# Ten steps in place of fourteen in a written-out self-attention: narrow key tiles in one bank, values in one piece, maxima as one stream

## The chip, the core and the metric

The kernel runs on one core of one Trainium2 chip. Its time is the device time of one launch in microseconds (us). TensorE (PE) multiplies matrices and loads its weights on a second track (PEld), VectorE (DVE) and ScalarE (ACT) read what TensorE leaves in PSUM, GpSimd (POOL) copies and clears, and SyncE (SP) issues most of the transfers (DMA).

## What is computed

The program is a small decoder of two layers for 4 sequences of 1024 tokens of 256 numbers: linear attention, a cross-attention, a routed feed-forward, then the self-attention that is changed here, a second cross-attention and a quantized feed-forward. The self-attention has 16 heads of 16 numbers. A global token is set ahead of the 1024 others, so there are 1025 keys, and a query sees the keys of its own block of 64 and of all earlier blocks:

```python
xg = jnp.concatenate([g, x], axis=1)                      # N = S + 1
blk = jnp.arange(N) // BLOCK_SIZE                         # 64
mask = blk[:, None] >= blk[None, :]
attn = jnp.einsum('bhqd,bhkd->bhqk', q, k) * scale
attn = jnp.where(mask[None, None], attn, -jnp.inf)
attn = jax.nn.softmax(attn, axis=-1)
```

## The kernel before

`self_attention` works in 16 turns of four heads each (four sequences, four groups of heads). Queries and keys lie in SBUF as `sl_qs` and `sl_ks`, split into bf16 parts that are stacked over the rows of the array, with mask rows beside them; one further row of `sl_qs`, the shift row, takes the negated maximum of each query, so that a score comes out of TensorE with its maximum already subtracted.

A turn has three kinds of TensorE work. **Maxima** (`maximum`, L2172): for a tile of 128 queries, scores against all the keys that it sees, two heads side by side on half of the array's rows, into one of two buffers `ps_m`; VectorE reduces each such unit to its maximum (L2154). There are 27 units in a turn, 26 wide ones of 192 to 512 keys and one for the last key alone. After the last one VectorE joins the parts (L2156), TensorE turns the result (`turn_neg`, L2183), VectorE copies it to `negT` (L2160), and SP sends it in two transfers into the shift row (`neg_back_in`, L2075). **Scores** (`scores`, L2188): one key tile of 128 keys against up to 512 queries, into one of three banks of `ps_x`; ScalarE takes the exponential of each (L2135) into `pT`, which is doubled by steps. **Values** (`values`, L2202): the four heads' `pT` against the values, in four strips of 32 columns of the array, summed over the steps of one half of the queries in the one bank `ps_o`, which ScalarE copies out at the end of each half (`copy_out`, L2120).

The turn's steps go over the halves of the queries (the late half first) and over the key tiles: widths 512, 512, 512, 512, 512, 385, 257, 129, 1 and then 512, 385, 257, 129, 1, which is 14 steps. TensorE's order is written out by hand in `pieces`: scores of heads 0 and 1 of a step, the first half of the columns of the values of the step before, scores of heads 2 and 3, the second half of those values. The first step of each half has its values in one piece. Between the pieces stand the units of the maxima of the next turn, dealt out by `m_until` so that they end at 0.9 of the turn's work; `turn_neg` follows one piece later. `maximum` waits until VectorE has reduced the unit two before, `scores` until the bank of three heads before has been read, the first piece of `values` until all four exponentials of its step are done. A turn begins with waits for the shift row (`neg_back`), the values (`v_done`, copied by GpSimd) and the next turn's loads. The first 12 turns run in a loop of three iterations of four turns on every engine (`turns`, L2067), the last four are written out.

SP's order in a turn is: `neg_back_in` for the next turn, the stores of this turn (8 transfers), the loads for the turn four later (26 transfers). The tiles are filled for the first time in the stage ahead, `self_attention_inputs`, where GpSimd clears `sl_vin` and SP writes the mask rows (`masks`).

Of the kernel before, what the change touches and what calls it, by code (L numbers as in the profile page):

```python
# [1744 lines left out]
class AttentionTiles:  # L1745
# [12 lines left out]
    def __init__(self, nc, ctx, q_parts, k_parts, v, mask_q, mask_k):  # L1758
# [3 lines left out]
        self.ks = ctx.enter_context(nc.sbuf_tensor("sl_ks", [P, R, R, N1 + 3], BF16))  # L1762
# [18 lines left out]
    def masks(self, sp):  # L1781
        n, at = self.NBLK, self.LEAD * HD
        for s in range(self.R):
# [9 lines left out]
    def loads(self, sp, b, s, start=False):  # L1793
# [6 lines left out]
        if start:  # L1800
            sp.wait_ge(self.zeroed, 1)
# [4 lines left out]
def self_attention_inputs(nc, x, global_token, w_q, w_k, w_v, q_parts, k_parts, v, ident, tiles):  # L1806
# [3 lines left out]
    with ExitStack() as ctx:  # L1810
# [66 lines left out]
        def _(pool):  # L1877
            pool.memset(tiles.vin[:], 0.0).then_inc(tiles.zeroed, 1)
# [108 lines left out]
def self_attention(nc, tiles, oT, sums, ident):  # L1987
# [5 lines left out]

    with ExitStack() as ctx:
# [8 lines left out]
        neg3 = pl.sb("neg3", [P, 3, 2, 2, CH])  # L2003
# [17 lines left out]
        NR = NM + 1  # L2021

        steps = []
        for h in (1, 0):
            for c in range(KT):
                lo, hi = max(0, c * P - 1, h * 512), (h + 1) * 512
                if lo < hi:
                    steps.append((h, c, lo, hi))
        NX = len(steps)
        first_of = {h: min(k for k, u in enumerate(steps) if u[0] == h) for h in range(2)}  # L2030
        last_of = {h: max(k for k, u in enumerate(steps) if u[0] == h) for h in range(2)}
        LONE = last_of[1]
        x_after = [sum(1 if k == LONE else R for k in range(K)) for K in range(NX + 1)]
        NXU = x_after[NX]

        pieces = []
        for k, (h, c, lo, hi) in enumerate(steps):
            w = steps[k - 1][3] - steps[k - 1][2] if k else 0
            cut = w // 2 if w > 128 and k - 1 not in first_of.values() else 0
            values_of = [("values", k - 1, (0, cut), 4 * cut)] if cut else []  # L2040
            rest_of = [("values", k - 1, (cut, w), 4 * (w - cut))] if w else []
            if k == LONE:
                pieces += [("scores", k, 0, 4)] + values_of + rest_of
            else:
                pieces += [("scores", k, 0, hi - lo), ("scores", k, 1, hi - lo)] + values_of
                pieces += [("scores", k, 2, hi - lo), ("scores", k, 3, hi - lo)] + rest_of

        work = [piece[3] + 120 for piece in pieces]
        m_work = [hi - lo + 120 for q, t, z, lo, hi in m_units]
        m_until = []  # L2050
        for i in range(len(work)):
            share = sum(work[:i + 1]) / (sum(work) * SPREAD) * sum(m_work)
            m_until.append(NM if share >= sum(m_work) else sum(1 for m in range(NM) if sum(m_work[:m + 1]) <= share))
        turn_neg_at = min(i for i, m in enumerate(m_until) if m == NM) + NEG_AFTER
# [12 lines left out]
        def turns(eng, body):  # L2067

            with eng.Fori(0, B - 1) as b:
                for s in range(R):  # L2070
                    body(b * R + s, b, s, False)
            for s in range(R):
                body((B - 1) * R + s, B - 1, s, True)

        def neg_back_in(sp, n_copied, s, k):  # L2075

            sp.wait_ge(m_done, 1 + n_copied * NR)
            for r in range(2):
# [40 lines left out]
        def _(act):  # L2119
# [20 lines left out]
            for p in range(2):  # L2140
                act.sem_inc(stored[p], n_stores)
# [413 lines left out]
```

## Time and profile before

| what | value |
|---|---|
| median of 3 runs | 2280.61 us (2280.45 to 2284.24) |
| profiled execution | 2278.89 us, of it 2277.1 us from the first to the last instruction |
| mean granted clock | 0.861 |
| TensorE busy | 1869.3 us, 82% of the span, 11856 matmuls |
| VectorE, ScalarE, GpSimd busy | 1326.8, 881.6, 547.3 us |
| exponentials L2135 | 832, 348.3 us |
| reductions L2154 | 416, 386.5 us |
| values L2213 | 3072 matmuls, 215.9 us |

The clock is the share of 2.4 GHz that TensorE was granted; it has two levels, 1.2 and 2.4 GHz. Matmuls overlap, so the time of one is best read from its start to the start of the next. A row of a timeline may stand for several instructions of one kind in a row (x2: two of them).

### The profile page before, as it was taken

The numbers are of one execution on the slowest core, as the hardware profiler recorded it, in microseconds if no ns is written. First come the engines' busy times: TensorE is split into PE (matmuls) and PEld (weight loads), VectorE is DVE, ScalarE is ACT, GpSimd is POOL, SyncE is SP. The second block draws the span as 40 slices with busy tenths as digits, with TensorE's granted clock in tenths as the row PEclk, the third lists the DMA queues.
The fourth block names the chain that finished last, engine by engine and source line by source line (L and its number), as shares of the span: only waits on it lengthen the run. The fifth ranks groups of instructions, "written<-read, shape, count | busy, mean of one in ns | idle before, by whom it ended". The sixth has DMA issues, their size and how long they took to land. (4 is left out here: it accounts for less than half of the span.)

```text
span 2277.1 us, 36335 instructions
## 1 busy us (share of the span) xinstructions
PE 1869.3 (82%) x11856; PEld 1158.0 (51%) x11856; DVE 1326.8 (58%) x2185; ACT 881.6 (39%) x1846; POOL 547.3 (24%) x490
## 2 busy tenths in 40 slices
PE   7986888679999999949589899899995747776597
PEld 4544555368778888836222222222322434444486
DVE  2345788645634446745567676666751546888344
ACT  1101433256324443212156666666662004333243
POOL 0002655400470005742100000000001216666000
PEclk7766999789999999979779898888986669988799
DMA  2214232142543333557732223232102330110211
GB/s 81 83 59 131 63 102 91 59 148 79 185 158 111 105 105 114 158 112 225 185 78 64 65 51 69 47 73 47 39 12 80 113 103 24 42 42 19 87 65 56
DMA packets 197874, 201.18 MB, mean 88 GB/s; under 512 B 45579, under 2 KB 172384, under 8 KB 197440
## 3 DMA queue, kind: packets, MB, share of 16 engines
q1 hardware_dynamic: 187584, 172.64, 26.9%
q0 software_dynamic: 6656, 16.80, 2.3%
q10 hardware_dynamic: 3456, 9.44, 1.3%
q8 instruction: 103, 1.69, 0.3%
q14 instruction: 75, 0.61, 0.1%
HBM read 121.98 MB, written 76.69 MB: 87 GB/s over the span
## 5 line engine op out<-in xcount | busy, mean ns | idle before, releaser
L2154 DVE TENSOR_REDUCE sa_neg<-sa_ps_m 128x2 f32<-128x576 f32 (+7 forms) x416 | 386.5, 966 | 164.9 <-PE sa_ps_m L2179 162.1
L2135 ACT ACTIVATE sa_pT<-sa_ps_x 128x512 f32<-128x512 f32 (+4 forms) x832 | 348.3, 471 | 212.3 <-PE sa_ps_x L2199 203.7
L2199 PE MATMUL sa_ps_x<-sl_qs,sl_ks 113*128 113x512 bf16 (+9 forms) x832 | 246.2, 359 | 25.1 <-ACT sa_pT L2135 9.2
L2213 PE MATMUL sa_ps_o<-sa_pT,sa_v 128*32 128x256 f32 (+9 forms) x3072 | 215.9, 358 | 1.3 <-ACT sa_pT L2135 0.3
L2179 PE MATMUL sa_ps_m<-sl_ks,sl_qs 64*128 64x288 bf16 (+8 forms) x896 | 151.1, 345 | 39.6 <-DMA sa_ident<-in_ident 20.4
L2179 PEld LDWEIGHTS sa_ps_m<-sl_ks,sl_qs 64*128 64x128 bf16 x896 | 41.2, 94 | 221.3 <-DVE sa_neg L2154 124.0
L2199 PEld LDWEIGHTS sa_ps_x<-sl_qs,sl_ks 113*128 113x128 bf16 (+1 forms) x832 | 61.7, 99 | 146.0 <-ACT sa_pT L2135 85.6
L2115 POOL COPY sa_v<-sl_vin 128x576 f32<-128x576 f32 x16 | 10.7, 666 | 473.6 <-DMA sl_vin<-values 472.9
L1468 PE MATMUL ff_ps_h<-ff_xS_high,ff_w_high 128*128 128x512 f32 x256 | 104.6, 409 | 9.6 <-DVE ff_xS_low L1220 9.5
L1083 POOL DMA_INDIRECT sorted_in<-ff_xr,ff_slot x64 | 68.4, 1068 | 155.9 <-DVE ff_slot L1292 133.8
L1468 PE MATMUL ff_ps_h<-ff_xS_low,ff_w_high 128*128 128x512 f32 x256 | 103.1, 403 | 0.0
L1468 PE MATMUL ff_ps_h<-ff_xS_high,ff_w_low 128*128 128x512 f32 x256 | 102.8, 401 | 0.0
L1091 POOL DMA_INDIRECT ff_late<-sorted_out,ff_slot x44 | 46.0, 1046 | 205.0 <-DMA sorted_out<-ff_late 192.9
L2213 PEld LDWEIGHTS sa_ps_o<-sa_pT,sa_v 128*32 128x32 f32 (+1 forms) x3072 | 63.5, 113 | 60.3 <-issue 47.9
L1385 DVE TENSOR_TENSOR ff_silu<-ff_silu,ff_ps_h 128x256 f32<-128x256 f32 x71 | 29.9, 421 | 104.3 <-ACT ff_silu L1189 104.3
L642 ACT ACTIVATE xa_e<-xa_e 128x1024 f32<-128x1024 f32 x32 | 33.8, 1057 | 134.4 <-POOL xa_e L581 134.4
L642 ACT ACTIVATE xb_e<-xb_e 128x1024 f32<-128x1024 f32 x32 | 33.8, 1057 | 127.4 <-POOL xb_e L581 127.4
L581 POOL TENSOR_TENSOR xa_e<-xa_e,xa_top 128x1024 f32<-128x1024 f32 x32 | 60.8, 1901 | 83.9 <-DVE xa_top L730 83.9
L1481 PE MATMUL ff_ps_y<-ff_w_high,ff_hS_high 128*128 128x256 f32 x256 | 74.8, 292 | 6.7 <-DVE ff_hS_low L1347 6.6
L1156 ACT ACTIVATE ff_hS_high<-ff_silu 128x512 fp32r<-128x512 f32 x64 | 40.4, 632 | 102.1 <-DVE ff_silu L1342 76.4
L581 POOL TENSOR_TENSOR xb_e<-xb_e,xb_top 128x1024 f32<-128x1024 f32 x32 | 61.1, 1910 | 77.7 <-DVE xb_top L730 77.7
L791 PE MATMUL xb_ps_t<-xb_ident,xb_e 128*128 128x128 f32 x256 | 41.4, 313 | 42.6 <-POOL xb_e L573 42.6
(321 smaller groups left out, 4251.1 us busy)
## 6 DMA issues: line engine op xcount, KB each, us to landing
sl_ks<-keys SPq DMA_DIRECT2D x192, 64.1 KB
sl_qs<-queries SPq DMA_DIRECT2D x192, 64.0 KB
sorted_in<-xa_zero SPq DMA_DIRECT2D x8, 1152.0 KB
ff_late<-sorted_in SPq DMA_DIRECT2D x71, 128.0 KB, 2.2
sorted_out<-ff_late SPq DMA_DIRECT2D x71, 128.0 KB, 1.7
ff_xr<-rows SPq DMA_DIRECT2D x16, 512.0 KB, 5.4
ff_late<-in_ff_up ACTq DMA_DIRECT2D x12, 512.0 KB, 4.2
queries<-si_parts SPq DMA_DIRECT2D x24, 256.0 KB
```

The costliest lines, as they stand in the source:

```text
L581: pool.tensor_tensor(e[:, s], e[:, s], top[:, s].to_broadcast([P, NH, S2]), ALU.subtract).then_inc(shifted, 1)
L642: act.activation(e[:, s], e[:, s], ACT.Exp).then_inc(exped, 1)
L791: last = pe.transpose(ps_t[:, r, u * P:(u + 1) * P], e[:, s, 8 * r + 2 * u:8 * r + 2 * u + 2], idn[:])
L1083: pool.indirect_dma_start(xs, bass.IndirectOffsetOnAxis(slot[:, j, n:n + 1], 0), xr[:, g % 2, t], None).then_inc(scattered[g % 2], 16)
L1091: pool.indirect_dma_start(back[c % 3][:, t, j], None, ys, bass.IndirectOffsetOnAxis(slot[:, j, n:n + 1], 0)).then_inc(gathered[c % 3], 16)
L1468: last = pe.matmul(ps_h[n % 2][:, m], w12[a][:, i, k, m * HID + c * P:m * HID + (c + 1) * P], xS[b][:, k], start=k == 0 and s == 0, stop=k ...
L1481: last = pe.matmul(ps_y[t // 2][:, (t % 2) * D:(t % 2 + 1) * D], hS[b][:, n % 2, t * P:(t + 1) * P], w3[a][:, i, c], start=u == 0 and t % ...
L2135: act.activation(pT[:, k % 2, g, 0:hi - lo], ps_x[:, (x_after[k] + g) % NB_X, 0:hi - lo], ACT.Exp, scale=0.25).then_inc(exped, 1)
L2154: dve.tensor_reduce(neg3[:, z, :, q, t], buf[:, :, 0:hi - lo], axis=AX.X, op=ALU.max, negate=True).then_inc(m_done, 1)
L2179: last = pe.matmul(ps_m[i % 2][:, g // 2, a:a + hi - lo], qs[rows, s, g, t * P:(t + 1) * P], ks[rows, s, g, lo:hi], start=True, stop=True)
L2199: last = pe.matmul(to[:, 0:hi - lo], ks[rows, s, g, c * P:(c + 1) * P], qs[rows, s, g, lo:hi], start=True, stop=True)
L2213: last = pe.matmul(ps_o[32 * g:32 * g + 32, 512 - w + a:512 - w + z], v4[0:rows, s, c, g], pT[0:rows, k % 2, g, a:z], start=k == first_of[ ...
```

## The change

The narrow key tiles of a half (widths 257, 129 and 1) become one step: their scores lie side by side in one bank (387 columns), one exponential reads all of it, and the values follow in three parts. The last key's tile is taken as a full tile of 128, for which `sl_ks` is made 1152 columns long and its end is cleared by GpSimd ahead of the mask rows. A turn then has 10 steps, of widths 512, 512, 512, 512, 512, 385, 387, 512, 385, 387.

TensorE's order in a step is: scores of heads 0 and 1, the whole values of the step before, a gap for maxima, scores of heads 2 and 3, a second gap. The values of a turn's last step stand in the first step of the next turn. The 27 units are taken from the widest tile down, counted through over all turns, and each has a due place: the last is due at 0.66 of the turn. Worked out from the lists in the diff, the eight widest units of turn n+2 (512, 512, 512, 512, 480, 480, 480, 480) stand in gaps 12 to 19 of turn n, one in each; the 19 others of turn n+1 in gaps 0 to 12: one each in gaps 0, 1, 2, 4, 6, 9 and 10, two each in gaps 3, 5, 7, 8, 11 and 12 (gap 12 has a third, the first of the eight); `turn_neg` stands in gap 14. Gaps 2k and 2k+1 belong to step k. Ahead of turn 0 come all 27 units of turn 0 and the eight of turn 1.

On ScalarE the copies of `ps_o` move behind the third exponential of the first step of the next half. `neg3` is doubled. The loops are gone: all 16 turns are written out on all engines, with constants in the waits. The core of the diff (added lines; what they replace stands above):

```diff
-        self.ks = ctx.enter_context(nc.sbuf_tensor("sl_ks", [P, R, R, N1 + 3], BF16))
+        self.ks = ctx.enter_context(nc.sbuf_tensor("sl_ks", [P, R, R, S + P], BF16))
...
+        sp.wait_ge(self.zeroed, 1)
...
-            sp.wait_ge(self.zeroed, 1)
+            sp.wait_ge(self.zeroed, 2)
...
+            pool.memset(tiles.ks[:, :, :, S:], 0.0).then_inc(tiles.zeroed, 1)
             pool.memset(tiles.vin[:], 0.0).then_inc(tiles.zeroed, 1)
...
-        neg3 = pl.sb("neg3", [P, 3, 2, 2, CH])
+        neg3 = pl.sb("neg3", [P, 2, 3, 2, 2, CH])
...
-        SPREAD, NEG_AFTER = 0.9, 1
+        steps = []
+        for h in (1, 0):
+            side = []
+            for c in range(KT):
+                lo, hi = max(0, c * P - 1, h * 512), (h + 1) * 512
+                if lo < hi and hi - lo > 257:
+                    steps.append((h, [(c, lo, hi, 0)]))
+                elif lo < hi:
+                    side.append((c, lo, hi, sum(z - a for _, a, z, _ in side)))
+            steps.append((h, side))
+        NX = len(steps)
+        widths = [sum(hi - lo for _, lo, hi, _ in parts) for _, parts in steps]
+        first_of = {h: min(k for k, u in enumerate(steps) if u[0] == h) for h in range(2)}
+        last_of = {h: max(k for k, u in enumerate(steps) if u[0] == h) for h in range(2)}
 
         m_units = []
-        for t in range(CH):
+        for t in reversed(range(CH)):
             w = min(P * t + 192, S)
             cuts = (0, w) if w <= 512 else (0, w // 2, w)
             m_units += [(q, t, z, cuts[z], cuts[z + 1]) for z in range(len(cuts) - 1) for q in range(2)]
         m_units.append((None, CH - 1, 2, S, N1))
         NM = len(m_units)
...
+        NG_M = 2 * NX
+        m_work = [2 * (hi - lo) + 120 for _, _, _, lo, hi in m_units]
+        gap_ends = [sum(w + 240 for w in widths[:j // 2]) + (widths[j // 2] + 240) * (0.45 if j % 2 == 0 else 0.95) for j in range(NG_M)]
+        whole, READY = sum(w + 240 for w in widths), 0.66
+        due = [(READY - sum(m_work[i:]) / sum(m_work)) * whole for i in range(NM)]
+        LEAD = sum(1 for d in due if d < 0)
+
+        def gap_of(d):
+            return min(j for j in range(NG_M) if gap_ends[j] >= d)
+        next_units = [[i for i in range(LEAD, NM) if gap_of(due[i]) == j] for j in range(NG_M)]
+        lead_units = [[i for i in range(LEAD) if gap_of(due[i] + whole) == j] for j in range(NG_M)]
+        turn_gap = max(j for j in range(NG_M) if next_units[j]) + 2
+
+        unit_at, turn_at, count = {}, {}, 0
+        for i in range(NM):
+            unit_at[0, i], count = count, count + 1
+        turn_at[0], count = count, count + 1
+        for i in range(LEAD):
+            unit_at[1, i], count = count, count + 1
+        for n in range(NT - 1):
+            for j in range(NG_M):
+                for i in next_units[j]:
+                    unit_at[n + 1, i], count = count, count + 1
+                if j == turn_gap:
+                    turn_at[n + 1], count = count, count + 1
+                for i in lead_units[j] if n + 2 < NT else ():
+                    unit_at[n + 2, i], count = count, count + 1
...
-            neg_back_in(sp, 1, 0, 0)
+            neg_back_in(0)
...
+            for n in range(NT):
+                b, s = n // R, n % R
+                if n + 1 < NT:
+                    neg_back_in(n + 1)
                 sp.wait_ge(o_copied, 1 + n * 2 + 2)
...
             for p in range(2):
-                sp.wait_ge(stored[p], 1 + n_stores * (NT // 2) + n_stores)
+                sp.wait_ge(stored[p], 1 + n_stores * (NT // 2))
...
-            def turn(n, b, s, tail):
-                pool.wait_ge(loaded[s], n_masks + b * n_loads + n_loads)
-                pl.settle(pool)
-                pool.tensor_copy(v4[:, s, :, :, 0:HD], vin[:, s]).then_inc(v_done, 1)
-            turns(pool, turn)
+            for n in range(NT):
+                pool.wait_ge(loaded[n % R], n_masks + (n // R + 1) * n_loads)
+                pool.tensor_copy(v4[:, n % R, :, :, 0:HD], vin[:, n % R]).then_inc(v_done, 1)
...
+            def copy_out(n, h):
+                act.wait_ge(pv_done, 1 + n * NX + last_of[h] + 1)
+                if n >= 2:
+                    act.wait_ge(stored[n % 2], 1 + n // 2 * n_stores)
+                act.activation(o4[:, n % 2, h], ps_o[:], ACT.Copy).then_inc(o_copied, 1)
+
+            for n in range(NT):
+                for k in range(NX):
+                    done = n * NX + k
+                    if done >= 2:
+                        act.wait_ge(pv_done, 1 + done - 1)
+                    for g in range(R):
+                        u = done * R + g
+                        act.wait_ge(x_ready, 1 + u + 1)
+                        act.activation(pT[:, k % 2, g, 0:widths[k]], ps_x[:, u % NB_X, 0:widths[k]], ACT.Exp, scale=0.25).then_inc(exped, 1)
+                        if g == 2 and k == first_of[0]:
+                            copy_out(n, 1)
+                        if g == 2 and k == first_of[1] and n:
+                            copy_out(n - 1, 0)
+            copy_out(NT - 1, 0)
...
+            def maximum(n, i):
+                q, t, z, lo, hi = m_units[i]
+                at = unit_at[n, i]
+                dve.wait_ge(m_ready, 1 + at + 1)
+                if q is None:
+                    dve.tensor_reduce(neg3[:, n % 2, z, :, :, t], ps_m[at % 2][:, :, 0:2, None], axis=AX.X, op=ALU.max, negate=True).then_inc(m_done, 1)
+                else:
+                    dve.tensor_reduce(neg3[:, n % 2, z, :, q, t], ps_m[at % 2][:, :, 0:hi - lo], axis=AX.X, op=ALU.max, negate=True).then_inc(m_done, 1)
+                if i == NM - 1:
+                    dve.wait_ge(m_done, 1 + at + 1)
+                    dve.tensor_reduce(neg[:].rearrange("p g t -> p (g t)"), neg3[:, n % 2].rearrange("p z r q t -> p (r q t) z"), axis=AX.X,
+                                      op=ALU.min).then_inc(neg_done, 1)
+
+            def copy_turned(n):
+                dve.wait_ge(m_ready, 1 + turn_at[n] + 1)
+                if n >= 2:
+                    dve.wait_ge(neg_back[n % 2], 1 + n // 2 * 32)
+                dve.tensor_copy(negT[:, n % 2], ps_m[turn_at[n] % 2][0:R * CH, 0, 0:P]).then_inc(m_done, 1)
+
+            for i in range(NM):
+                maximum(0, i)
+            copy_turned(0)
+            for i in range(LEAD):
+                maximum(1, i)
+            for n in range(NT - 1):
+                for j in range(NG_M):
+                    for i in next_units[j]:
+                        maximum(n + 1, i)
+                    if j == turn_gap:
+                        copy_turned(n + 1)
+                    for i in lead_units[j] if n + 2 < NT else ():
+                        maximum(n + 2, i)
...
+            def maximum(n, i):
+                s, at = n % R, unit_at[n, i]
+                if i == 0:
+                    pe.wait_ge(loaded[s], n_masks + (n // R + 1) * n_loads)
+                if at >= 2:
+                    pe.wait_ge(m_done, 1 + at - 1)
+                    last = pe.matmul(ps_m[at % 2][:, g // 2, a:a + hi - lo], qs[rows, s, g, t * P:(t + 1) * P], ks[rows, s, g, lo:hi],
+                pe.wait_ge(m_done, 1 + turn_at[n] - 1)
+                pe.transpose(ps_m[turn_at[n] % 2][0:R * CH, 0, 0:P], neg[:].rearrange("p g t -> p (g t)"), idn[:]).then_inc(m_ready, 1)
+
+            def scores(n, k, g):
+                s, u = n % R, (n * NX + k) * R + g
+                rows = tiles.of_all(g)
+                if u >= NB_X:
+                    pe.wait_ge(exped, 1 + u + 1 - NB_X)
+                for c, lo, hi, to in steps[k][1]:
+                    last = pe.matmul(ps_x[:, u % NB_X, to:to + hi - lo], ks[rows, s, g, c * P:(c + 1) * P], qs[rows, s, g, lo:hi],
+                                     start=True, stop=True)
+                last.then_inc(x_ready, 1)
+
+            def values(n, k):
+                h, parts = steps[k]
+                pe.wait_ge(exped, 1 + (n * NX + k + 1) * R)
+                if k == first_of[h]:
+                    pe.wait_ge(v_done, 1 + n + 1)
+                    if n or h == 0:
+                        pe.wait_ge(o_copied, 1 + n * 2 + (1 - h))
+                for c, lo, hi, at in parts:
+                    rows, w = P if c < CH else 1, hi - lo
+                        last = pe.matmul(ps_o[32 * g:32 * g + 32, 512 - w:512], v4[0:rows, n % R, c, g], pT[0:rows, k % 2, g, at:at + w],
+                                         start=k == first_of[h], stop=k == last_of[h] and c == parts[-1][0], skip_group_check=True)
+                last.then_inc(pv_done, 1)
+
+            def gap(n, j):
+                if n + 1 < NT:
+                    for i in next_units[j]:
+                        maximum(n + 1, i)
+                    if j == turn_gap:
+                        turn_neg(n + 1)
+                    for i in lead_units[j] if n + 2 < NT else ():
+                        maximum(n + 2, i)
+
+            pe.wait_ge(tiles.zeroed, 2)
+                maximum(0, i)
+            for i in range(LEAD):
+                maximum(1, i)
+            for n in range(NT):
+                pe.wait_ge(neg_back[n % 2], 1 + n // 2 * 32 + 32)
+                for k in range(NX):
+                    scores(n, k, 0)
+                    scores(n, k, 1)
+                    if k:
+                        values(n, k - 1)
+                    elif n:
+                        values(n - 1, NX - 1)
+                    gap(n, 2 * k)
+                    scores(n, k, 2)
+                    scores(n, k, 3)
+                    gap(n, 2 * k + 1)
+            values(NT - 1, NX - 1)
```

## Rows read from the trace of the kernel before

**Rows 1.** Windows: busy us of each engine, granted clock, DMA share, GB/s.

```profile
core 0: us, PE busy (x) PEld busy (x) DVE busy (x) ACT busy (x) POOL busy (x), PEclk, DMA share, GB/s
1150.74:1722.50 571.76, 525.41 (x4823) 165.84 (x4823) 372.73 (x435) 367.84 (x881) 9.34 (x14) 0.88 0.25 54
1334.14:1370.20 36.06, 33.72 (x306) 10.54 (x306) 24.86 (x29) 22.45 (x55) 0.67 (x1) 0.88 0.27 60
1326.20:1330.40 4.20, 2.67 (x34) 1.17 (x35) 3.61 (x6) 1.65 (x6) 0.00 (x0) 1.00 0.00 0
1330.50:1340.70 10.20, 9.07 (x70) 2.42 (x62) 2.78 (x5) 6.03 (x16) 0.00 (x0) 0.50 0.25 53
1694.29:1722.50 28.21, 26.54 (x248) 7.99 (x248) 0.00 (x0) 22.00 (x55) 0.00 (x0) 0.85 0.06 12
```

**Rows 2.** Timeline of TensorE around two turns' ends: start, us, instruction, idle before.

```profile
1297.32 1.03 PE L2199 MATMUL sa_ps_x<-sl_qs,sl_ks 113*128 113x512 bf16 x2 [4.22 <-issue]
...
1329.81 0.28 PE L2186 MATMUL sa_ps_m<-sa_ident,sa_neg 128*32 128x128 f32 x1 [0.90 <-DVE sa_neg L2156]
...
1334.14 1.03 PE L2199 MATMUL sa_ps_x<-sl_qs,sl_ks 113*128 113x512 bf16 x2 [1.09 <-DMA sl_qs<-sa_negT]
```

**Rows 3.** Timeline of TensorE inside turn 4, at the full clock.

```profile
1304.09 0.60 PE L2199 MATMUL sa_ps_x<-sl_qs,sl_ks 113*128 113x512 bf16 x2
1304.63 0.36 PE L2179 MATMUL sa_ps_m<-sl_ks,sl_qs 64*128 64x448 bf16 x2
1304.92 0.64 PE L2213 MATMUL sa_ps_o<-sa_pT,sa_v 128*32 128x256 f32 x8
1305.49 0.30 PE L2179 MATMUL sa_ps_m<-sl_ks,sl_qs 64*128 64x288 bf16 x2
...
1313.44 0.50 PE L2199 MATMUL sa_ps_x<-sl_qs,sl_ks 113*128 113x385 bf16 x2
1313.88 0.35 PE L2179 MATMUL sa_ps_m<-sl_ks,sl_qs 64*128 64x416 bf16 x2
...
1324.12 0.34 PE L2199 MATMUL sa_ps_x<-sl_qs,sl_ks 128*128 128x385 bf16 x1 [0.54 <-ACT sa_pT L2135]
1324.39 1.06 PE L2213 MATMUL sa_ps_o<-sa_pT,sa_v 128*32 128x512 f32 x8
1325.39 0.61 PE L2179 MATMUL sa_ps_m<-sl_ks,sl_qs 64*128 64x512 bf16 x4
1325.93 0.40 PE L2199 MATMUL sa_ps_x<-sl_qs,sl_ks 113*128 113x257 bf16 x2
1326.25 0.53 PE L2213 MATMUL sa_ps_o<-sa_pT,sa_v 128*32 128x192 f32 x8
```

**Rows 4.** Timeline of ScalarE in the same turn.

```profile
1304.52 1.08 ACT L2135 ACTIVATE sa_pT<-sa_ps_x 128x512 f32<-128x512 f32 x2 [1.65 <-PE sa_ps_x L2199]
...
1323.05 0.63 ACT L2123 ACTIVATE sa_o<-sa_ps_o 128x512 f32<-128x512 f32 x1
1323.53 1.69 ACT L2135 ACTIVATE sa_pT<-sa_ps_x 128x385 f32<-128x385 f32 x4
```

**Rows 5.** Timeline of VectorE in the same turn.

```profile
1313.55 3.99 DVE L2154 TENSOR_REDUCE sa_neg<-sa_ps_m 128x2 f32<-128x832 f32 x4 [0.49 <-PE sa_ps_m L2179]
...
1325.82 3.49 DVE L2154 TENSOR_REDUCE sa_neg<-sa_ps_m 128x2 f32<-128x1024 f32 x3 [1.63 <-PE sa_ps_m L2179]
```

**Rows 6.** Timeline of TensorE: the first scores after the lead-in.

```profile
1150.74 1.03 PE L2199 MATMUL sa_ps_x<-sl_qs,sl_ks 113*128 113x512 bf16 x2 [3.08 <-DMA sl_qs<-sa_negT]
```

**Rows 7.** Timeline of SP's queue: shift row, first store, last load of a turn.

```profile
1330.54 1.17 SPq L2080 DMA_DIRECT2D sl_qs<-sa_negT  x2
1333.87 0.36 SPq L2096 DMA_DIRECT2D attended<-sa_o  x1
...
1351.66 0.28 SPq L1803 DMA_DIRECT2D sl_vin<-values  x1
```

**Rows 8.** Timelines of GpSimd and of SP at the start of the stage ahead.

```profile
1002.16 2.02 POOL L1878 MEMSET sl_vin<- 128x2304 f32 x1 [8.63 <-POOLq L61]
...
1005.48 0.66 SPq L1787 DMA_DIRECT2D sl_qs<-in_mask_q  x1
```

More of the change, by code:

```diff
@@ L2033, in self_attention @@
[L2033 to L2054, printed above, removed]
+        NG_M = 2 * NX
+        m_work = [2 * (hi - lo) + 120 for _, _, _, lo, hi in m_units]
@@ L2065, in self_attention @@
         sums_v = sums.rearrange("(s g) (b t) -> s b g t", g=R, b=B)
[L2067 to L2078, printed above, removed]
-                row = tiles.shift_row(r)
-                sp.dma_start(qs[row:row + 1, s, 2 * r:2 * r + 2].rearrange("o g (i t) -> o (g i) t", t=P),
-                             negT[2 * CH * r:2 * CH * (r + 1), s % 2]).then_inc(neg_back[s % 2], 16)
@@ L2140, in _ @@
-            for p in range(2):
-                act.sem_inc(stored[p], n_stores)
-            turns(act, turn)
+            def copy_out(n, h):
[16 more added lines that the diff above has]
+                            copy_out(n - 1, 0)
@@ L2202, in values @@
-            def values(n, s, k, part):
-                h, c, lo, hi = steps[k]
-                rows, w = (P, hi - lo) if c < CH else (1, 1)
-                a, z = part
-                if a == 0:
-                    pe.wait_ge(exped, 1 + n * NXU + x_after[k + 1])
-                    if k in first_of.values():
-                        pe.wait_ge(o_copied, 1 + n * 2 + (1 - h))
-                    pl.settle(pe)
-                for g in range(R):
-                    last = pe.matmul(ps_o[32 * g:32 * g + 32, 512 - w + a:512 - w + z], v4[0:rows, s, c, g],
-                                     pT[0:rows, k % 2, g, a:z], start=k == first_of[h], stop=k == last_of[h],
-                                     skip_group_check=True)
-                if z == w:
-                    last.then_inc(pv_done, 1)
@@ L2223, in _ @@
             turn_neg(0)
-            def turn(n, b, s, tail):
-                ahead = not (tail and s == R - 1)
-                pe.wait_ge(neg_back[s % 2], 1 + (b * 2 + s // 2) * 32 + 32)
-                pe.wait_ge(v_done, 1 + n + 1)
-                if ahead:
-                    nxt = (s + 1) % R
-                    pe.wait_ge(loaded[nxt], n_masks + (b + (s + 1) // R) * n_loads + n_loads)
-                done = 0
-                for i, (what, k, part, _) in enumerate(pieces):
-                    if what == "scores":
-                        scores(n, s, k, part)
-                    else:
-                        values(n, s, k, part)
-                    if ahead:
-                        for m in range(done, m_until[i]):
-                            maximum(n + 1, nxt, m)
-                        done = m_until[i]
-                        if i == turn_neg_at:
-                            turn_neg(n + 1)
-                values(n, s, NX - 1, (0, 1) if steps[NX - 1][1] == CH else (0, steps[NX - 1][3] - steps[NX - 1][2]))
```

84 lines of the change are left out of this document (9 added, 75 removed).

## The prediction

> **What bounds the kernel now.** I read the windows of the stage first [rows 1]. From the first scores to the last values it takes 571.8 us, about a quarter of the span, in 16 turns of some 36 us. TensorE is busy 525.4 us of that, 92%; a turn shows 33.7 of 36.06 us busy, VectorE 24.9, ScalarE 22.5. So TensorE's own order is the path, and the reader is to see two things that make its time long. The clock is 0.88 in the mean: with two levels that is a low share of 2 x 0.12 = 0.24, about 8.6 us of each turn. And it falls at one place: up to 1330.4, at the end of a turn, the clock is still full while TensorE is busy only 2.67 of 4.20 us; from 1330.5 to 1340.7 it is 0.50, though TensorE is busy 9.07 of 10.20 us there.
>
> The timeline of TensorE around the turns' ends says why it idles there [rows 2]: 0.90 us until VectorE has joined the maxima, 1.09 us until the shift row has come back by DMA, and, at a back edge of the loop, 4.22 us of nothing that the profile shows. The loop goes round twice, so the latter is worth some 8 us in all. The first pair of scores of a turn takes 1.03 us at the low level, against 0.60 for the same pair inside the turn [rows 2, 3].
>
> **What the change removes.** Prices are from start to start at the full clock [rows 3]. A pair of wide scores takes 0.54, a 385 pair 0.44, a 257 pair 0.32. Half a wide value takes 0.57, a whole one 1.00: each piece costs 0.14 beside its columns, so four of the six wide steps save 0.14 each. A unit of 448 keys takes 0.29, two of 512 in a row 0.54: about 0.10 beside the columns, once for a row of units. TensorE's work in a turn is then: scores 12 x 0.54 + 4 x 0.44 + 4 x 0.55 (387 columns in three matmuls: at least the 385 pair's 0.44, at most three times 0.32; I take a value near the former, since the columns are the same) = 10.5; values 6 x 1.00 + 2 x 0.79 (0.14 and 385/512 of 0.86) + 2 x 0.90 (0.79 to 1.07, with no or two further pieces) = 9.4; units, 10112 keys at 0.19 per 448 plus 0.10 for each gap that has any, 6.2, with 0.3 for the last unit and the turning, 6.5. The sum is 26.4 us.
>
> **What it adds: a hand-over in each step.** The values of a step now stand in one piece, and ahead of them only a gap and one pair of scores separate them from their last exponentials. From the start of the second pair of a wide step, its first exponential starts after 0.43 (1304.09 to 1304.52) and two take 1.08 [rows 3, 4]; the way back to TensorE takes about 0.17 (the first of four 385 exponentials, at 0.42 each, ends at 1323.95; the pair that waited for it starts at 1324.12). That is 1.68. TensorE's own work in the meantime is 0.54 + 0.29 + 0.54 = 1.37 with one unit in the gap, so it waits. Then come the values, 1.00, and a unit, 0.29, until the next second pair: 2.97 us per wide step, 17.8 for six. The 385 steps take 0.38 + 0.85 + 0.17 + 0.79 + 0.29 = 2.48, the 387 ones 2.59: together 10.1. The copies of `ps_o` stand between the third and the fourth exponential now, and the values behind them wait for both: 0.48 each (1323.05 to 1323.53), 1.0 in a turn. That makes 28.9 us.
>
> **Waits for VectorE.** Its 24.9 us of reductions fit into such a turn, but there are two buffers, and where a gap has two units, the second waits for the reduction of the unit in the gap before. A reduction takes 1.00 us for 832 numbers and 1.16 for 1024 [rows 5], by the line through these about 0.84 for 640 and 0.62 for 384. In steps 1 to 3 the second unit comes 1.1 us after the one that it needs, which needs about 1.4: 0.3 us each, 0.9. In step 5 and gap 12 VectorE needs 0.84 + 2 x 0.62 + 0.4 + 1.16 = 3.6 us against a step of 2.48: 1.1, and 0.5 for the units that TensorE issues more there. Step 6, with a unit of 512 in each gap and the turning, gives 0.4. Sum 2.9; nothing at the least, since the excess could fall into the hand-over waits, and 4 at the most, if it never does. I take 2.9: **31.8 us per turn**.
>
> **What lies elsewhere.** The shift row is taken home in gap 14, some 10 us ahead of the next turn, and needs about 3 by the lead-in, where nothing covers it [rows 6]: the wait at the turns' ends goes. SP is the queue to look at. It takes 17.8 us from the first store to the last load (1333.87 to 1351.66) and 1.2 for the shift row [rows 7], all in one order. The stores start with the copy-out, about 4 us into the next turn; so the shift row is issued by 23 and lands by 26 at the latest, 6 us ahead of need. That cover is thin only if a turn came to 27. Loads for turn n+2 are needed earlier, in gap 12 of turn n, but are issued in turn n-1, a turn ahead. The lead-in grows by eight reductions, 4 x 1.16 + 4 x 1.1 = 9.0 us, less the 3.08 that TensorE sits idle there now, less about 1 that VectorE finishes behind TensorE: +5, and +2 because turn 0 starts at the low level. The clearing of the end of `sl_ks` is smaller (2,048 columns of bf16) than the 2,304 columns of `sl_vin` that took 2.02 us; it starts at 1002.2 and ends ahead of 1004.2, and SP comes to the mask rows, which now wait for it, at 1005.48 [rows 8]: nothing. If it took over 3.3 us, the masks would start later by the excess, and SP has the waits of a whole stage to make that up in.
>
> **The sum.** Turns 0 to 13: 14 x 31.8 = 445.2. Turn 14 has no eight leading units: about 29.6. Turn 15 has no units: 28.9 - 10 x 0.29 + 0.9 for the last values = 26.9. Lead-in 7. That is 508.7 us. To this comes the clock. In the changed order the longest waits lie in step 5 (1.1 us, among narrow matmuls) and behind the copies (0.9 us), and such a place is where the clock falls today [rows 1]. I take one fall in every second turn. A low stretch like that of 1330.5 costs about 0.43 of its 9.07 busy us (0.60 against 1.03), 3.9; half of it goes into waits that are there anyway: 2 x 7 = 14. Sum 522.7 against 571.8, a gain of 49.1 us. The profiled execution took 2278.9, 1.7 less than the median of the runs, so 2229.8 there and 2231 as a median.
>
> **The rivals.** (a) *The hand-overs are hidden and the clock stays up.* TensorE's 26.4 us would rule, with a unit more or less per gap 27.5: 14 x 27.5 + 26 + 25 + 7 = 443, a time of 2152. For it: today TensorE idles hardly at all inside a turn (0.54 us at 1324.12 alone in rows 3). Against it: today each half of the values lies behind other work, in the change none does. (b) *The clock falls in every turn, as it does now.* With 0.24 of TensorE's 26.4 us at 1.72 times the length, a turn takes 0.72 x 0.24 x 26.4 = 4.6 us more, half or all of it: 34.1 to 36.4, which with the other parts as above makes 2250 to 2282, 2266 in the middle. For it: a turn has ten waits of 0.3 to 1.1 us where now it has three or four. Against it: the wait of 0.54 us at 1324.12 did not bring the clock down; it was full until 1330.4. The Trainium skill has this case ("TensorE: Matmul & The Clock Gate", the section on a second failure mode, psum-queue depth-cycling): a kernel that goes round PSUM banks idles a little between groups of matmuls, often enough that the clock goes up and down. By that section it would be this rival's time; no run here shows yet whether waits this short do it. (c) *Slower: the low level holds for half of each turn*, because the waits of steps 5 to 7 and of step 0 follow one another and the clock does not recover between them. The place is step 5 to step 0 of the next turn, the price 0.72 x 0.5 x 26.4 = 9.5 us with a quarter of it hidden, 38.9 us per turn and a time of 2317. It decides once a turn passes (571.8 - 29.6 - 26.9 - 7) / 14 = 36.3 us, which is a low share of 0.24 if nothing of it is hidden and near 0.5 if half is. (d) *No gain*: the waits for exponentials and reductions add up to what is removed, at 36 us per turn, though the clock is full; for that the hand-over would have to take 0.4 us more per step than rows 3 and 4 give.
>
> **How the numbers follow.** My forecast 0.57, with a range of its own of 2200 to 2255; (a) 0.13; (b) 0.17; (c) 0.08; (d) 0.05. The range runs from between (a) and the forecast to the middle of (b): 2185 to 2268, which leaves out most of (a), (c) and (d) and the upper half of (b). A difference of 0.2%, 4.6 us, is about what runs of this kernel can tell from none (the three spread over 3.8). Faster: the forecast, (a) and nearly all of (b), 0.87; same 0.05; slower 0.08.
>
> **What would show it.** First scores to first scores of the next turn near 32 us; TensorE busy some 27 us of it plus what the low clock adds; waits of TensorE for ScalarE ahead of each step's values, longest in the two steps with a copy; waits for reductions in gaps 3, 5, 11 and 12; no wait for the shift row and none of 4 us; the scores of turn 0 about 5 us later in the stage. I am wrong if a turn takes under 29 us (then hand-overs are hidden), if the mean clock of the stage stays at 0.88 or below, or if TensorE waits for transfers.

## The result, and the profile after

The changed kernel takes 2203.52 us in the median of 4 runs (2200.2 to 2206.19), against 2281.15 for the kernel before on the same chip: a ratio of 0.9656, 95% interval 0.964 to 0.9673. The forecast was 2231 with a range from 2185 to 2268; the sign and the range held, the gain of 78 us is half as large again as the 50 that were forecast, and the time lies in the faster half of the range.

Windows of the stage after (columns as in [rows 1]): the lead-in from the first maxima to the first scores, then all turns, then the length of one turn.

```profile
core 0: us, PE busy (x) PEld busy (x) DVE busy (x) ACT busy (x) POOL busy (x), PEclk, DMA share, GB/s
1129.68:1162.12 32.44, 18.03 (x73) 3.71 (x73) 30.92 (x36) 0.00 (x0) 3.81 (x4) 0.50 0.36 78
1162.12:1642.40 480.28, 423.84 (x3482) 138.71 (x3527) 359.94 (x429) 329.91 (x671) 9.34 (x14) 1.00 0.36 62
1316.39:1346.76 30.37, 26.93 (x223) 8.85 (x225) 24.51 (x30) 20.70 (x42) 0.67 (x1) 1.00 0.36 72
```

Against [rows 1], the turns take 480.3 us in place of 571.8, and the granted clock is 1.00 in place of 0.88: it rises once, some 5 us into turn 0, and does not fall again before the stage ends. Each of the turns 1 to 13 takes 30.36 or 30.37 us from its first exponential to that of the next (some matmul records are missing from this trace, so turns are measured on ScalarE); before, a turn took 34.5 to 36.8, and 39.6 and 39.9 where the loop went round.

What TensorE still waits for stands in its waits (us in total, times, longest), taken from 1200 to 1560, which is 12 turns:

```profile
PE sa_ps_o L2218 <- ACT sa_pT L2134: 14.1, 23, 0.6
PE sa_ps_m L2189 <- DVE sa_neg L2150: 8.7, 35, 0.3
PE sa_ps_m L2189 <- DVE sa_neg L2148: 8.6, 12, 0.7
PE sa_ps_x L2204 <- issue: 5.7, 36, 0.2
```

Two waits for exponentials in a turn, 1.2 us; four for reductions, 1.45; three short ones of 0.16 that the profile puts down to nothing: together 3.1 us of 30.4. The view lists waits from 0.15 us up. No wait for the shift row or for the join is left. The timeline of TensorE shows where the longest lie: in gap 12 (1304.80), ahead of the values of step 7 (1310.02), and ahead of those of step 0 of the next turn (1318.21). The values of step 1 (1321.48) wait for nothing, though the second unit of gap 3 (1320.69) waited for VectorE.

```profile
1303.80 0.28 PE L2189 MATMUL sa_ps_m<-sl_ks,sl_qs 64*128 64x192 bf16 x6
1304.80 0.39 PE L2189 MATMUL sa_ps_m<-sl_ks,sl_qs 64*128 64x512 bf16 x2 [0.72 <-DVE sa_neg L2148]
...
1308.83 0.56 PE L2204 MATMUL sa_ps_x<-sl_qs,sl_ks 113*128 113x385 bf16 x2
1310.02 1.07 PE L2218 MATMUL sa_ps_o<-sa_pT,sa_v 128*32 128x512 f32 x8 [0.64 <-ACT sa_pT L2134]
...
1316.98 0.65 PE L2204 MATMUL sa_ps_x<-sl_qs,sl_ks 113*128 113x512 bf16 x2
1318.21 1.06 PE L2218 MATMUL sa_ps_o<-sa_pT,sa_v 128*32 128x512 f32 x8 [0.59 <-ACT sa_pT L2134]
1319.21 0.35 PE L2189 MATMUL sa_ps_m<-sl_ks,sl_qs 64*128 64x416 bf16 x2
1319.49 0.61 PE L2204 MATMUL sa_ps_x<-sl_qs,sl_ks 128*128 128x512 bf16 x2
1320.03 0.35 PE L2189 MATMUL sa_ps_m<-sl_ks,sl_qs 64*128 64x416 bf16 x2
1320.69 0.32 PE L2189 MATMUL sa_ps_m<-sl_ks,sl_qs 64*128 64x352 bf16 x2 [0.30 <-DVE sa_neg L2150]
1320.94 0.60 PE L2204 MATMUL sa_ps_x<-sl_qs,sl_ks 113*128 113x512 bf16 x2
1321.48 1.06 PE L2218 MATMUL sa_ps_o<-sa_pT,sa_v 128*32 128x512 f32 x8
```

ScalarE in step 0 explains the wait of 0.59: the copy of `ps_o` stands between the exponential of the third head (1316.59) and that of the fourth, the first of the three at 1317.56, and the values need all four. ScalarE had been idle for 0.50 us just before the third.

```profile
1316.59 0.60 ACT L2134 ACTIVATE sa_pT<-sa_ps_x 128x512 f32<-128x512 f32 x1 [0.50 <-PE sa_ps_x L2204]
1317.08 0.59 ACT L2124 ACTIVATE sa_o<-sa_ps_o 128x512 f32<-128x512 f32 x1
1317.56 1.59 ACT L2134 ACTIVATE sa_pT<-sa_ps_x 128x512 f32<-128x512 f32 x3
```

### The profile page after: what moved, and what is told of

Its sections match the earlier page's. It is cut to its first block and busy times, and to the rows that moved or that the text cites. A ratio compares the mean times of both kernels' runs of the same rounds, so it can differ in the third digit from the quotient of the medians.

```text
span 2204.4 us, 30538 instructions
## 1 busy us (share of the span) xinstructions
PE 1786.7 (81%) x10529; PEld 1137.5 (52%) x10576; DVE 1322.4 (60%) x2185; ACT 844.1 (38%) x1636; POOL 549.8 (25%) x491
## 3 DMA queue, kind: packets, MB, share of 16 engines
q8 instruction: 84, 1.38, 0.3%
## 5 line engine op out<-in xcount | busy, mean ns | idle before, releaser
L2150 DVE TENSOR_REDUCE sa_neg<-sa_ps_m 128x2 f32<-128x1024 f32 (+7 forms) x416 | 381.1, 964 | 86.7 <-PE sa_ps_m L2189 85.8
L2134 ACT ACTIVATE sa_pT<-sa_ps_x 128x512 f32<-128x512 f32 (+2 forms) x640 | 318.4, 557 | 182.3 <-PE sa_ps_x L2204 158.2
L2189 PE MATMUL sa_ps_m<-sl_ks,sl_qs 64*128 64x512 bf16 (+8 forms) x896 | 144.9, 336 | 58.8 <-DVE sa_neg L2150 24.8
L2204 PE MATMUL sa_ps_x<-sl_qs,sl_ks 113*128 113x512 bf16 (+9 forms) x849 | 174.9, 305 | 10.7 <-issue 7.0
L2218 PE MATMUL sa_ps_o<-sa_pT,sa_v 128*32 128x512 f32 (+5 forms) x1792 | 160.9, 451 | 21.0 <-ACT sa_pT L2134 19.8
L2116 POOL COPY sa_v<-sl_vin 128x576 f32<-128x576 f32 x16 | 10.7, 667 | 406.5 <-DMA sl_vin<-values 406.4
L2218 PEld LDWEIGHTS sa_ps_o<-sa_pT,sa_v 128*32 128x32 f32 (+1 forms) x1792 | 39.6, 108 | 76.8 <-ACT sa_pT L2134 65.3
L1347 DVE TENSOR_TENSOR ff_hS_low<-ff_silu,ff_hS_high 128x512 fp32r<-128x512 f32 x64 | 44.3, 692 | 52.7 <-ACT ff_hS_high L1156 52.7
```

The source lines that it names most:

```text
L2134: act.activation(pT[:, k % 2, g, 0:widths[k]], ps_x[:, u % NB_X, 0:widths[k]], ACT.Exp, scale=0.25).then_inc(exped, 1)
L2150: dve.tensor_reduce(neg3[:, n % 2, z, :, q, t], ps_m[at % 2][:, :, 0:hi - lo], axis=AX.X, op=ALU.max, negate=True).then_inc(m_done, 1)
L2189: last = pe.matmul(ps_m[at % 2][:, g // 2, a:a + hi - lo], qs[rows, s, g, t * P:(t + 1) * P], ks[rows, s, g, lo:hi], start=True, stop=True)
L2204: last = pe.matmul(ps_x[:, u % NB_X, to:to + hi - lo], ks[rows, s, g, c * P:(c + 1) * P], qs[rows, s, g, lo:hi], start=True, stop=True)
L2218: last = pe.matmul(ps_o[32 * g:32 * g + 32, 512 - w:512], v4[0:rows, n % R, c, g], pT[0:rows, k % 2, g, at:at + w], start=k == first_of[h] ...
```

## The experiments

Ten further runs were made. The table puts the medians of all beside the stage's time in the profile (first maxima to last copy of `ps_o`) and the usual length of a turn, both read on timelines; "others" is the rest of the span, whose code is the same in all of them but for the mask rows. The runs stood on several chips, so ratios, with 95% intervals, are against the kernel before on the same chip; kernels are compared by ratios, stages and turns, and not by medians alone. The median of the kernel before was 2283.73 beside written out, end with the turn, narrow apart and halves; 2285.38 beside changed again, copies, half the reductions and the two together; 2287.99 beside 0.75 and 0.64.

| kernel | median us | ratio (interval) | stage | others | turn |
|---|---|---|---|---|---|
| before | 2281.15 | 1 | 599.2 | 1677.9 | 34.5 to 39.9 |
| changed | 2203.52 | 0.9656 (0.964 to 0.9673) | 512.8 | 1691.6 | 30.37 |
| changed, again | 2197.69 | 0.9617 (0.9584 to 0.965) | 512.4 | 1683.5 | 30.37 |
| before, written out | 2268.23 | 0.9927 (0.9908 to 0.9947) | 583.6 | 1688.0 | 34.4 to 36.7 |
| before, maxima end at 0.75 | 2270.24 | 0.9937 (0.9912 to 0.9961) | 582.3 | 1683.6 | 33.6 to 38.1 |
| changed, maxima end with the turn | 2262.98 | 0.991 (0.9888 to 0.9931) | 577.6 | 1684.1 | 34.3 to 36.0 |
| changed, narrow tiles apart | 2236.25 | 0.9788 (0.9769 to 0.9806) | 549.0 | 1690.5 | 32.48 |
| changed, values in halves | 2197.56 | 0.962 (0.9603 to 0.9638) | 506.3 | 1691.1 | 30.09 |
| changed, copies earlier | 2185.73 | 0.9554 (0.9521 to 0.9586) | 498.4 | 1686.7 | 29.38 |
| changed, half the reductions | 2166.43 | 0.9472 (0.944 to 0.9504) | 481.0 | 1685.1 | 28.99 |
| halves and copies earlier | 2174.17 | 0.9513 (0.9472 to 0.9554) | 491.6 | 1682.8 | 29.11 |
| the same, last unit due at 0.64 | 2169.41 | 0.9491 (0.947 to 0.9512) | 485.0 | 1681.0 | 28.60 |

**The changed kernel again.**

> The changed kernel once more, to have it on the same chip as the next three and to see what the stages that did not change vary by. 0.966 of the kernel before; a turn 30.37 us again, clock 1.00 in all turns; the rest of the kernel within 10 us of the first profile of it.

The stage came out the same to 0.4 us, the others differ by 8 us. Over all twelve profiles the others lie between 1677.9 and 1691.6, with the kernel before at the low end. The stage gained 86.4 us in the first pair of profiles and the span only 72.7; the 13.7 us between them are as much as the unchanged stages vary by. On the second chip the medians differ by 87.7 us, as much as the stage gained, so a cost of the change to the other stages is not seen, though one of a few us cannot be ruled out. Single turns, which agree to 0.01 us, tell small differences better than totals.

**The loop alone.**

```diff
-            with eng.Fori(0, B - 1) as b:
+            for b in range(B):
                 for s in range(R):
-                    body(b * R + s, b, s, False)
-            for s in range(R):
-                body((B - 1) * R + s, B - 1, s, True)
+                    body(b * R + s, b, s, b == B - 1)
```

> The kernel before with all 16 turns written out and nothing else changed. Theory: the loop costs its two back edges alone, 4.2 and 3.9 us, so about -8 us against the kernel before (2273), and the clock of the stage stays near 0.88 because it still falls at each turn's end. Rival: register arithmetic for the looped waits held TensorE up everywhere, or the clock fell because of the loop; then -30 us or more (2250 or less).

The stage lost 15.6 us, between the theory and its rival: the two turns of 39.6 and 39.9 us are gone, which is the 8 us of the theory, and the clock of the turns is a little higher, 0.91 in place of 0.88:

```profile
1158.00:1686.00 528.00, 476.53 (x4528) 156.70 (x4573) 371.84 (x434) 342.99 (x826) 9.34 (x14) 0.91 0.31 57
```

A turn still takes 34.4 to 36.7 us, 35.2 in the mean against 35.7 for those before that held no back edge, and the clock goes on falling at the turns' ends. So register arithmetic was not the limit.

**The stream over the turns' ends.** All 27 units inside one turn, in the same ten steps:

```diff
-        due = [(READY - sum(m_work[i:]) / sum(m_work)) * whole for i in range(NM)]
+        due = [0.9 * sum(m_work[:i]) / sum(m_work) * whole for i in range(NM)]
```

> The changed kernel with all 27 units of a turn's maxima inside the turn ahead of it, spread over 0.9 of it, and the turning in the last gaps (no unit runs on over a turn's end). Theory: TensorE again waits at the turns' ends for the join and for the shift row, and the clock falls there; a turn takes 34 to 36 us in place of 30.4 and the whole about 2265 to 2285. Rival: the stream over the turns' ends saves only its own waits of some 2 us per turn and the clock stays at 1.00; about 2235. Second rival: fewer and larger pieces carry the gain, and this stays within 10 us of the changed kernel (2213).

The turn is back at 34.3 to 36.0 us. The end of one on TensorE's timeline, and the clock of turns 1 to 14 in a window:

```profile
1324.21 0.27 PE L2196 MATMUL sa_ps_m<-sa_ident,sa_neg 128*32 128x128 f32 x1
1327.18 0.60 PE L2204 MATMUL sa_ps_x<-sl_qs,sl_ks 113*128 113x512 bf16 x2 [2.70 <-DMA sl_qs<-sa_negT]
...
1331.02 1.03 PE L2204 MATMUL sa_ps_x<-sl_qs,sl_ks 113*128 113x512 bf16 x2
```

```profile
1187.65:1676.52 488.87, 395.48 (x3109) 120.80 (x3150) 339.32 (x406) 290.60 (x588) 8.01 (x12) 0.94 0.31 54
```

TensorE waits 2.70 us for the shift row, and a pair of scores that starts soon after takes 1.03 us in place of 0.60: the clock has fallen. Without the stream 65 of the stage's 86.4 us are lost again, though all the larger pieces are still there. In the waits from 1200 to 1600, 11.5 turns, TensorE waited 30.9 us for the shift row in 11 turns, 2.8 each, 31.5 us for reductions, 2.75 per turn in place of 1.45, and 4.6 us for exponentials ahead of values, 0.4 in place of 1.2. That is 3.3 of the 4.5 us by which a turn grew; the rest, 1.2 us, is what is left for the low level. The run moves all 27 units and not only the eight that ran on, and the waits for reductions show that VectorE's work is more crowded in it.

**The shift row earlier in the kernel before.** One constant:

```diff
-        SPREAD, NEG_AFTER = 0.9, 1
+        SPREAD, NEG_AFTER = 0.75, 1
```

> The kernel before with one constant changed: its 27 units end at 0.75 of the turn's work in place of 0.9, so that the shift row comes home earlier, inside one turn. Theory: VectorE's 24.9 us then have to fit into three quarters of a turn, so TensorE waits for reductions in that part and a turn cannot fall below 24.9 / 0.75 = 33.2 us; no wait for the shift row, clock near 1.00, turn 33.5 to 34.5, about -25 us (2258). Rival: what fell at the turn's end was the clock because of the narrow tiles there, not because of the waits; then the clock still falls and the time stays within 10 us of before.

The waits for the shift row went, and the stage gained 16.9 us, less than the 25 of the theory. Turns without a low stretch and without a back edge take 33.56 to 33.79 us, near the 33.2 that VectorE allows. The wait for the join now stands in the middle, 1.1 to 1.2 us in every turn, and the clock falls behind it in seven of the fifteen turns; four of these hold one low stretch of 3.4 us and nothing else, and take 34.75 to 34.84. On TensorE's timeline a whole value behind it takes 1.94 us, in place of 1.06 at the full clock:

```profile
1323.75 0.24 PE L2213 MATMUL sa_ps_o<-sa_pT,sa_v 1*32 1x1 f32 x8
1325.18 0.28 PE L2186 MATMUL sa_ps_m<-sa_ident,sa_neg 128*32 128x128 f32 x1 [1.20 <-DVE sa_neg L2156]
...
1326.74 1.94 PE L2213 MATMUL sa_ps_o<-sa_pT,sa_v 128*32 128x512 f32 x8
```

So an earlier due place did not do it by itself in this kernel: with all units inside three quarters of a turn, VectorE's 24.9 us hold the turn at 33.2, and a wait that can bring the clock down is still there.

**Narrow tiles apart.** The branch that gathers them is taken out, each key tile is a step.

```diff
-            side = []
...
-                if lo < hi and hi - lo > 257:
+                if lo < hi:
                     steps.append((h, [(c, lo, hi, 0)]))
-                elif lo < hi:
-                    side.append((c, lo, hi, sum(z - a for _, a, z, _ in side)))
-            steps.append((h, side))
```

> The changed kernel with the narrow key tiles as steps of their own, 14 in a turn. Theory: 4 more steps with a hand-over between TensorE and ScalarE each, 16 more exponentials of ScalarE, about +1.5 us per turn, 2225. Rival: the narrow tiles only fill gaps that TensorE has anyway, no difference, 2204. Second rival: the clock falls at the narrow tiles, as it does in the kernel before, then over 2240.

A turn takes 32.48 us, 2.1 more, where the theory had 1.5, and 36 of the stage's 86.4 us are lost again; with the 65 that go without the stream that is more than the whole, so the parts of the change overlap. The clock is 1.00 in the mean from 1196 to 1650: the narrow tiles do not bring it down in every turn. They may once: in the one turn of 33.20 us it fell for 3.4 us at 1511.4, at the end of a stretch of narrow pieces in which no wait was longer than 0.40 us, and a pair of 385 that usually takes 0.56 took 0.82. TensorE is busier with the same columns, 28.9 us of a turn (403.81 of 454.00 in this window) against 26.9, which is nearly all of the difference: the pieces are what a step of its own costs.

```profile
1196.07:1650.07 454.00, 403.81 (x3093) 121.40 (x3134) 334.55 (x399) 309.91 (x812) 8.00 (x12) 1.00 0.33 59
```

```profile
1511.38 0.59 PE L2185 MATMUL sa_ps_m<-sl_ks,sl_qs 64*128 64x512 bf16 x2 [0.40 <-DVE sa_neg L2146]
...
1513.42 0.82 PE L2200 MATMUL sa_ps_x<-sl_qs,sl_ks 113*128 113x385 bf16 x2
```

The turn before had the same wait of 0.40 us at the same place (1478.91) and kept the full clock.

**Values in halves.** The second half of the columns behind the second pair of scores, in the six steps that have one part and do not begin a half (`before` is the step before):

```diff
...
-                        values(n, k - 1)
...
+                        values(*before, 0)
                     gap(n, 2 * k)
                     scores(n, k, 2)
                     scores(n, k, 3)
...
+                        values(*before, 1)
                     gap(n, 2 * k + 1)
```

> The changed kernel with the values of six steps of each turn in two halves, the second behind the second pair of scores, as before the change. Theory: each cut costs the 0.14 us that the prediction gave it, 0.84 us per turn, and nothing is won, because TensorE does not wait ahead of most values; 2216. Rival, the prediction's hand-over: the halves hide the wait for the last two exponentials, which costs about 0.3 us in six steps of a turn; then 2190 or less.

Between the two: 30.09 us per turn, 0.28 less, and 24.05 in place of 26.03 for the last turn, where no maxima fill the gaps. In the total this cannot be told from the changed kernel run again (0.962 and 0.9617). The cuts cost TensorE some 0.5 us of a turn (381.87 us busy of 418.78 from 1193.15 to 1611.93, 27.4 per turn in place of 26.9), 0.09 each, but hide more. What they hide in a full turn is not the hand-over but waits for reductions: 0.85 us per turn in place of 1.45, the one of the 512 unit in gap 12 0.4 in place of 0.72. So the whole values, a part of the change, lose 0.28 us per turn in the order that it gives TensorE.

**Copies earlier.**

```diff
-                        if g == 2 and k == first_of[0]:
+                        if g == 1 and k == first_of[0]:
```

and the same for `first_of[1]`.

> The changed kernel with the copies of ps_o behind the second exponential of their step in place of the third, where ScalarE is idle. Theory: the waits of 0.59 and 0.64 us of TensorE for ScalarE in steps 0 and 7 go, 1.0 to 1.2 us per turn, about -17 us against the changed kernel. Rival: VectorE's rate sets the turn's length, the time goes into waits for reductions; -5 us or less.

0.99 us per turn, just under the theory, and the waits for exponentials are gone from the list for the same stretch, 1200 to 1560; those for reductions stand as they did:

```profile
PE sa_ps_m L2189 <- DVE sa_neg L2150: 9.2, 37, 0.3
PE sa_ps_m L2189 <- DVE sa_neg L2148: 8.6, 12, 0.7
PE sa_ps_x L2204 <- issue: 5.9, 37, 0.2
```

**Half the reductions.**

```diff
-                    ... ps_m[at % 2][:, :, 0:hi - lo], axis=AX.X, op=ALU.max, negate=True)
+                    ... ps_m[at % 2][:, :, 0:(hi - lo) // 2], axis=AX.X, op=ALU.max, negate=True)
```

> The changed kernel with VectorE reading only the first half of each wide unit's columns (half of the maxima is left out). Theory: TensorE's waits for reductions go, 0.72 + 0.25 + 0.30 + 0.20 us in a turn, about 1.5 us per turn and -23 us against the changed kernel. Rival, the prediction's reading: the wait for the last two exponentials ahead of each step's values lies under these waits and takes their place, so that a turn loses less than 0.5 us; -8 us or less.

1.38 us per turn, near the theory, but as a balance. Start to start, the units of gaps 3, 5, 7, 9, 11 and 12 come 1.8 us sooner in all, more than the listed waits, since those under 0.15 us count too. Waits for the last exponentials came in their place in three steps, 0.07 to 0.3 us each, 0.4 together. And one wait did not go: the 512 unit behind the one-key unit still waits 0.52 us, in place of 0.72.

```profile
1313.20 0.39 PE L2189 MATMUL sa_ps_m<-sl_ks,sl_qs 64*128 64x512 bf16 x2 [0.52 <-DVE sa_neg L2148]
```

The total gained more than the theory said because the lead-in, which VectorE sets, became 11 us shorter too.

**Both mends.** Halves and copies earlier in one kernel.

> Values in halves as in the run with halves, and the copies of ps_o behind the second exponential. Theory: the two gains add, -6 and -17, about -23 us against the changed kernel, some 2181. Rival: with both kinds of waits for ScalarE gone VectorE holds the turn at no less than 29.5 us, and the sum is -12 or less.

The turn takes 29.11 us, 1.26 less: the two gains, 0.28 and 0.99, add to within 0.01.

**Another place for the units.** On top of that:

```diff
-        whole, READY = sum(w + 240 for w in widths), 0.66
+        whole, READY = sum(w + 240 for w in widths), 0.64
```

> Values in halves and copies behind the second exponential, and the due place of the last unit at 0.64 of the turn in place of 0.66, so that gap 12 holds the one-key unit and a 512 unit, with no 192 unit beside them. Theory: the wait of 0.4 us for reductions ahead of that 512 unit goes and some of the others move; a turn 28.5 to 28.9 us against 29.11, about -5 us against the run without it. Rival: waits for reductions only change places, since VectorE's work in a row stays the same; within 3 us of it.

28.60 us per turn; the wait behind the one-key unit is gone, and TensorE is busy 95.8% of the turns 1 to 14:

```profile
1186.96:1585.45 398.49, 381.59 (x3765) 133.05 (x3806) 335.57 (x399) 292.06 (x589) 8.01 (x12) 1.00 0.37 67
```

Of the versions that leave nothing out this has the shortest turn and stage, 5.1% below the kernel before in the median; its ratio alone cannot be told from that of the run above, whose interval overlaps. The rival is out: the waits for reductions did not only change places, those that are listed fell from 10.7 us in the stretch from 1200 to 1560 to 3.7.

## Why the prediction was right, and where it was off

*What bounds the kernel* held: TensorE's order, with the clock. Its work was put at 26.4 us per turn and is 26.93 busy. *The turns' ends* held: without the stream the wait for the shift row, the low clock and 65 us come back. *The back edges* held at 8 us. *The lead-in* held: 32.4 us from the first maxima to the first scores, where it was 27.4 before, 5 more as worked out. Waits for reductions stood in gaps 3, 5, 11 and 12, as foretold. *SP as the queue to look at* held: the last load is issued at 1333.41 and the shift row only at 1338.41, when it is ready; SP had 5 us to spare.

```profile
1333.41 0.44 SPq L1804 DMA_DIRECT2D sl_vin<-values  x1
1338.41 1.15 SPq L2086 DMA_DIRECT2D sl_qs<-sa_negT  x2
```

*The clearing and the masks* cost nothing: the memset took 1.80 us, and the mask rows start 3.32 us behind the start of the stage's loads in both kernels. *The copies between the exponentials* held, 1.0 us per turn foretold and 0.99 won by moving them.

Two terms were too large, and they make up most of the 37.4 us that the stage's sum missed (522.7, against 480.3 for the turns and 5.0 for the longer lead-in). That the total missed by 27 us and not by as much is luck: the other stages came out slower in this run.

**The clock**: 14 us for a fall in every second turn, against none. The waits are there, but spread (0.16 to 0.72 us, nine in a turn, TensorE busy 26.93 of 30.37), and the clock bore all of them for the 475 us from its rise to the stage's end. So rival (b) did not come, and the Trainium skill's case of small waits between groups ("TensorE: Matmul & The Clock Gate", the section on psum-queue depth-cycling) did not come with waits of this size in the changed kernel. What makes the clock fall is shown only in part. It fell in every turn with single waits of 2.7 us and more, and before the change with 0.8 to 0.9 us among narrow pieces [rows 2]; but 1.1 to 1.2 us among narrow pieces brought it down in seven turns of fifteen, and once it fell where no wait was longer than 0.40 us. So the length of the longest wait does not settle it.

**The waits in a turn**: 31.8 us was the sum, 30.37 the measurement, 14 x 1.43 = 20.0 us. The step that failed is the hand-over in each step. The waits for the last exponentials (0.31 in each of six wide steps) and those for reductions (2.9) were added up, though a unit that TensorE waits for in the gap ahead of the values is time in which the exponentials finish. Three of the six wide steps (1, 2 and 3) have two units in that gap, where the 0.31 was worked out with one; there the values start without a wait, as at 1321.48 above. The only listed waits ahead of values are the two behind a copy, 1.2 us. The reductions measured 1.45 of the 2.9 in listed waits, and the run with half of them shows some 0.4 us of hand-overs lying under them. Turn 15, without units, shows the hand-over bare: 2.57 us from values to values, against 2.97 - 0.29 = 2.68 as worked out. So its price was right, and charging it on top of the other waits was wrong.

```profile
1624.53 1.06 PE L2218 MATMUL sa_ps_o<-sa_pT,sa_v 128*32 128x512 f32 x8
...
1627.10 1.07 PE L2218 MATMUL sa_ps_o<-sa_pT,sa_v 128*32 128x512 f32 x8
```

The rest of the 37.4 is 2.4 us in turns 14 and 15 and 1.0 in the start of turn 0. Rival (a), hidden hand-overs, was half right: 30.4 lies between its 27.5 and the 31.8. In most steps the hand-overs are hidden behind units; what is left are the copies and the reductions, which the earlier copies (0.99 us) and half the reductions (1.38) take away.

No run takes the clock's fall away and leaves the waits, but single turns do. With the maxima ending at 0.75, turns with one low stretch of 3.4 us take 1.1 us more in the mean than those without, and with the narrow tiles apart the one turn with such a stretch takes 0.72 more. Before the change the clock was low for some 137 us of the turns (a low share of 0.24 of 571.8 us, from the granted 0.88), after it for 4.8. At these two prices per stretch that is some 28 to 43 of the 86.4 us, an estimate, since most low stretches before were longer than 3.4 us; the rest is waits and pieces.

## What to carry to other kernels

Where one engine works for the turn after next, let its units run on over the turn's end, so that the last result is due in mid-turn: the wait at the end goes, and here the fall of TensorE's clock behind it went too. Waits that an engine meets in the same stretch overlap, so bound each step by the later of them, not by their sum: here the sum was 1.4 us per turn too large. A copy put between two exponentials is paid for by whoever waits for the second; look for the stretch in which that engine sits idle.

## What was not expected of the hardware

The clock stayed at 2.4 GHz through 475 us with nine waits of 0.16 to 0.72 us in each 30.4, but fell each turn behind a single wait of 2.7 us. The same wait of 1.2 us, in the same place of the same kernel, brought it down in some turns and not in others. And the stages whose code did not change varied by 14 us between profiles, more than some of the differences looked for here.
